# Attention output turned into the outgoing row by ScalarE and GpSimd instead of VectorE

### What is the reference?

```python
def reference(x, ctx_2048, L0_ffn_w_router, L0_ffn_w_fc, L0_ffn_w_proj):   # x, ctx: (32, 128, 512)
    def _L0_xattn_ref(q, k, v):                  # 8 heads
        qh = q.reshape(b * h, d // h, m)         # b = 32, h = 8, d // h = 16, m = 512
        kh, vh = ...                             # the same of k and v
        qk = jnp.einsum('bdm,bdn->bmn', qh, kh) * scale
        sm = jax.nn.softmax(qk, axis=-1)
        ret = jnp.einsum('bmn,bcn->bcm', sm, vh)
        return ret.reshape(b, c, m)
    def _L0_ffn_ref(x, w_router, w_fc, w_proj):  # 2 experts, hidden 2048
        x_flat = x.reshape(-1, dim)              # 4096 tokens
        probs = jax.nn.softmax(x_flat @ w_router.T, axis=-1)
        top_idx = jnp.argmax(probs, axis=-1)
        top_weight = jnp.take_along_axis(probs, top_idx[:, None], axis=1)[:, 0]
        h = jnp.einsum('nd,ehd->enh', x_flat, w_fc)
        a = jnp.square(jnp.where(h >= 0, h, 0.5 * h))
        expert_out = jnp.einsum('enh,edh->end', a, w_proj)
        mask = (top_idx[None, :] == jnp.arange(num_experts)[:, None]).astype(x.dtype)
        return jnp.einsum('end,en->nd', expert_out, mask * top_weight[None, :]).reshape(...)
    x = x + _L0_xattn_ref(_layernorm(x, axis=-1), ctx_2048, ctx_2048)
    x = x + _L0_ffn_ref(_layernorm(x, axis=-1), L0_ffn_w_router, L0_ffn_w_fc, L0_ffn_w_proj)
    return x
```

### What does the change do?

The turned attention output of step 2 is made in a bank of ScalarE's ring, not of VectorE's. ScalarE copies it into the row, GpSimd adds the residual there, and VectorE takes the row's statistics from step 4 on (before: from step 3 on), the router's difference and choice in step 5 (before: step 4). The rings' orders get 37 entries for ScalarE and 35 for VectorE (before: 36 each), so the bank now depends on the iteration as well. On GpSimd the power for the row comes after the query's low part, which no longer waits for the difference.

```diff
-        V_MORE = {0: 1, 2: 4, 4: 3, 6: 0}
-        A_MORE = {1: 1, 3: 4, 5: 1, 6: 2}
+        V_MORE = {0: 1, 4: 3, 6: 0}
+        A_MORE = {1: 1, 2: 4, 3: 4, 5: 1, 6: 2}
...
-            return v_bank[n % len(v_bank)], filled(V_ORDER, v_exists, it, n - len(v_bank) + 1)
+            return v_bank[(it * len(V_ORDER) + n) % len(v_bank)], filled(V_ORDER, v_exists, it, n - len(v_bank) + 1)
...
-            return a_bank[n % len(a_bank)], filled(A_ORDER, a_exists, it, n - len(a_bank) + 1)
+            return a_bank[(it * len(A_ORDER) + n) % len(a_bank)], filled(A_ORDER, a_exists, it, n - len(a_bank) + 1)
...
                     if it > 0:
-                        sp.wait_ge(v_read, v_through(it, 2, MORE))
+                        sp.wait_ge(summed, it)
                     sp.dma_start(x_res[:, :], x[it]).then_inc(res_loaded, 16)
...
                 if has(it - 1):
-                    power(row[:, last, M + 1:M + 2], row[:, last, M + 1:M + 2], ve2, mv2_done, ve2_done, rstd2_done, it - 1)
+                    pool.wait_ge(a_read, a_through(it, 2, MORE))
+                    pool.wait_ge(res_loaded, 16 * it)
+                    pool.tensor_tensor(row[:, last, 0:M], row[:, last, 0:M], x_res[:, :], ALU.add).then_inc(summed, 1)
                 if has(b):
                     pool.wait_ge(q_hi_done, b + 1)
-                    if has(it - 1):
-                        pool.wait_ge(ldiff_done, it)
                     pool.tensor_tensor(qparts[:, LO, :], qf[:, :], qparts[:, HI, :].bitcast(F32),
                                        ALU.subtract).then_inc(q_lo_done, 1)
+                if has(it - 1):
+                    power(row[:, last, M + 1:M + 2], row[:, last, M + 1:M + 2], ve2, mv2_done, ve2_done, rstd2_done, it - 1)
+                if has(it - 1):
+                    pool.wait_ge(ldiff_done, it)
...
                     exps(it, s, range(2, GH))
+                    if s == 2 and has(it - 1):
+                        move_row(it, it - 1, (r + 2) % RING)
...
+            def move_row(it, b, slot_r):
+
+                sc.wait_ge(a_filled, a_through(it, 2, MORE))
+                if b >= RING:
+                    sc.wait_ge(scattered, 16 * (b - RING + 1))
+                nc.scalar.activation(row[:, slot_r, 0:M], a_slot(it, 2, MORE)[0][:, :], ACT.Copy).then_inc(a_read, 1)
...
+                if s == 2:
+
+                    pe.wait_ge(v_read, v_through(it, 0, MORE))
+                    wait(pe, a_read, before)
+                    for k in range(NCH):
+                        last = nc.tensor.transpose(bank[:, k * P:(k + 1) * P], o_norm[:, k, :], ident[:, :])
+                    last.then_inc(a_filled, 1)
...
-            def residual(it, b, r):
-
-                dve.wait_ge(v_filled, v_through(it, 2, MORE))
-                dve.wait_ge(res_loaded, 16 * (b + 1))
-                if not isinstance(b, int) or b >= RING:
-                    dve.wait_ge(scattered, 16 * (b - RING + 1))
-                nc.vector.tensor_tensor(row[:, r, 0:M], v_slot(it, 2, MORE)[0][:, :], x_res[:, :],
-                                        ALU.add).then_inc(v_read, 1)
-
             def row_stats(it, b, r):
 
-                dve.wait_ge(v_read, v_through(it, 2, MORE))
+                dve.wait_ge(summed, b + 1)
...
                         if has(last):
-                            if (s, j) == (2, 4):
-                                residual(it, last, lr)
-                            if (s, j) == (3, 1):
+                            if (s, j) == (4, 0):
                                 row_stats(it, last, lr)
-                            if (s, j) == (3, 4):
+                            if (s, j) == (4, 2):
                                 row_moments(last, lr)
-                            if (s, j) == (4, 2):
+                            if (s, j) == (5, 0):
                                 difference(last, lr)
-                            if (s, j) == (4, 3):
+                            if (s, j) == (5, 2):
                                 choose(last, lr)
```

More of the change, by code:

```diff
@@ L217, in build_program @@
         rsum_done = [sem("rsum_done0"), sem("rsum_done1")]
+        summed = sem("summed")
         stats2_done, mv2_done, ve2_done, rstd2_done = (
@@ L292, in v_exists @@
         def v_exists(it, s, j):
-            return has(score_unit(it, s, j)[0]) if j < MORE else has(it + {0: -1, 2: -1, 4: 1, 6: 0}[s])
+            return has(score_unit(it, s, j)[0]) if j < MORE else has(it + {0: -1, 4: 1, 6: 0}[s])
         def a_exists(it, s, j):
-            return has(quad(it, s)[0]) if j < MORE else has(it + {1: 0, 3: 0, 5: 3, 6: -1}[s])
+            return has(quad(it, s)[0]) if j < MORE else has(it + {1: 0, 2: -1, 3: 0, 5: 3, 6: -1}[s])
         def filled(order, exists, it, place):
@@ L338, in a_slot @@
                     return drain_a_bank[n % size], a_through(*DRAIN_A[n - size])
-                users = [entry for k, entry in enumerate(A_ORDER) if k % len(a_bank) == n and entry[0] < LEAD]
+                users = [entry for k, entry in enumerate(A_ORDER) if ((NB - 2) * len(A_ORDER) + k) % len(a_bank) == n and entry[0] < LEAD]
                 return drain_a_bank[n], a_through(NB - 2, *users[-1]) if n < len(a_bank) else 0
             n = A_ORDER.index((s, j))
-            return a_bank[n % len(a_bank)], filled(A_ORDER, a_exists, it, n - len(a_bank) + 1)
+            return a_bank[(it * len(A_ORDER) + n) % len(a_bank)], filled(A_ORDER, a_exists, it, n - len(a_bank) + 1)
         def flip_of_quad(n):
@@ L976, in more_for_vector @@
                     transposed(o_sb[:, 1, :], bank, v_filled)
[L977 to L982, removed]
                 if s == 4:
```

### What did one profiled run look like?

One profiled execution on the slowest core, in us unless ns is written; L12 is line 12 of the kernel. 1 busy time (PEld: TensorE's weight loads), 2 busy tenths in 40 slices (PEclk: granted clock), 3 DMA queues, 4 the chain that ended last, 5 costly groups with the idle time before them and its releaser, 6 DMA issues. The chain is left out here.

```text
span 1605.3 us, 25174 instructions
## 1 busy us (share of the span) xinstructions
PE 1542.0 (96%) x8340; PEld 948.3 (59%) x8340; DVE 1009.3 (63%) x1887; ACT 930.8 (58%) x1752; POOL 437.1 (27%) x817
## 2 busy tenths in 40 slices
PE   5999999999999999999859999999999999999997
PEld 2444444444444444444338777888888888888885
DVE  7899999999999999999332133232333323233322
ACT  2789888888888888888823233333333333333332
POOL 4354555555455455454310010010101001010100
PEclk9999999999999999999979999999999999999999
DMA  4455554555665665674247766666666666666640
GB/s 152 148 170 177 188 189 159 199 186 190 226 209 177 215 214 180 207 232 129 87 158 291 290 225 210 205 210 210 210 210 201 218 186 208 211 210 184 215 136 27
DMA packets 156943, 306.93 MB, mean 191 GB/s; under 512 B 12240, under 2 KB 49104, under 8 KB 156048
## 3 DMA queue, kind: packets, MB, share of 16 engines
q1 hardware_dynamic: 151536, 288.21, 55.6%
q0 software_dynamic: 5280, 17.11, 2.7%
HBM read 202.18 MB, written 50.92 MB: 158 GB/s over the span
## 5 line engine op out<-in xcount | busy, mean ns | idle before, releaser
L1187 DVE TENSOR_REDUCE maxes<-v_bank 128x1 f32<-128x512 f32 x1024 | 633.8, 676 | 6.8 <-PE v_bank L913 5.4
L741 ACT ACTIVATE probs<-a_bank 128x512 f32<-128x512 f32 x1007 | 535.0, 605 | 92.7 <-PE a_bank L928 87.5
L913 PE MATMUL v_bank<-kst,qst 64*128 64x512 f32 x1024 | 403.2, 472 | 13.3 <-DMA qst<-pad_row 9.0
L928 PE MATMUL a_bank<-qst,kst 64*128 64x512 f32 x1007 | 370.8, 449 | 6.5 <-ACT probs L741 6.4
L928 PEld LDWEIGHTS a_bank<-qst,kst 64*128 64x128 f32 x1007 | 168.6, 185 | 288.2 <-ACT probs L741 187.9
L1337 DVE TENSOR_TENSOR leaky<-v_bank,half_h 128x512 f32<-128x512 f32 x132 | 91.3, 692 | 335.3 <-ACT half_h L847 335.3
L847 ACT ACTIVATE half_h<-v_bank 128x512 f32<-128x512 f32 x132 | 79.2, 600 | 379.8 <-PE v_bank L1074 333.8
L942 PE MATMUL o_bank<-probs,vt 128*32 128x512 f32 x2048 | 273.6, 606 | 5.7 <-ACT probs L741 5.0
L718 POOL DMA_INDIRECT out<-rows_in x33 | 34.7, 1051 | 748.1 <-DVE rows_in L1361 742.6
L1095 PE MATMUL a_bank<-w_buf,act_t 128*128 128x512 f32 x864 | 223.4, 397 | 0.0
L913 PEld LDWEIGHTS v_bank<-kst,qst 64*128 64x128 f32 x1024 | 176.3, 189 | 33.6 <-DVE maxes L1187 17.3
(11 more groups left out here) (133 smaller groups left out, 1478.2 us busy)
## 6 DMA issues: line engine op xcount, KB each, us to landing
w_buf<-up_t SPq DMA_DIRECT2D x120, 512.0 KB, 4.3
w_buf<-down_t SPq DMA_DIRECT2D x120, 512.0 KB, 4.2
kst<-kparts SPq DMA_DIRECT2D x96, 256.0 KB, 5.1
qst<-qparts SPq DMA_DIRECT2D x96, 256.0 KB
up_t<-w_parts SPq DMA_DIRECT2D x32, 512.0 KB, 3.9
down_t<-w_parts SPq DMA_DIRECT2D x32, 512.0 KB, 4.4
w_buf<-up_t SPq DMA_DIRECT2D x6, 2048.0 KB, 11.7
w_buf<-down_t SPq DMA_DIRECT2D x6, 2048.0 KB, 10.3
```

What stands on the lines that cost most here:

```text
L741: nc.scalar.activation(probs[:, q % 4, j, :], a_slot(it, s, j)[0][:, :], ACT.Exp, scale=SCALE).then_inc(a_read, 1)
L913: nc.tensor.matmul(bank[:, :], qst[top:top + HALF, slot, hp, c * P:(c + 1) * P], kst[top:top + HALF, slot, hp, :], start=True, stop=True). ...
L928: nc.tensor.matmul(bank[:, :], kst[top:top + HALF, slot, hp, c * P:(c + 1) * P], qst[top:top + HALF, slot, hp, :], start=True, stop=True). ...
L1187: nc.vector.reduce_max(maxes[:, score_slot(r, s), n:n + 1], v_slot(it, s, j)[0][:, :], AX.X).then_inc(v_read, 1)
```

### How long did it take before?

| what | value |
|---|---|
| median of 3 runs | 1609.73 us (1609.28 to 1612.34) |
| profiled execution | 1607.03 us, its span 1605.3 us |
| TensorE matmuls (PE) | 1542.0 us busy, 96% of the span |
| VectorE (DVE) | 1009.3 us, 63% |
| ScalarE (ACT) | 930.8 us, 58% |
| GpSimd (POOL) | 437.1 us, 27% |

### What happened to the run time?

Change in run time: +1.3%.

The changed kernel took 1631.1 us (median of 4 runs, 1629.29 to 1631.59), the kernel before 1609.79 us beside it: ratio 1.0127, 95% interval 1.0110 to 1.0145, 21.3 us slower.

What follows compares the result with a forecast made beforehand. The prediction took VectorE to bound the attention stage. A gain of 0.25 to 0.3 us in each of 31 iterations, 8 to 9 us, less about 1 us at the end, gave 1602 us, range 1592 to 1613.

Steps and rivals of the forecast that it cites:

- VectorE bounds the stage, and its addition is worth up to 0.62 us an iteration: Attention stage: VectorE is full, so taking the residual addition off it saves at most 19 us over some 31 iterations.
- The chain of ScalarE and TensorE has 0.94 us of room, so the copy still leaves 0.35 of it: Attention iteration: after a copy of 0.55 to 0.6 us, at least 0.35 of the 0.62 us is gained if work is even.
- The work isn't spread evenly, as the copy falls into the crowded steps 2 and 3: ScalarE's steps 2 and 3, with eight exponentials and five other wide operations: a further VectorE starvation of 0.1 us per iteration.
- the likeliest case: Attention stage: a gain of 0.25 to 0.3 us in each of 31 iterations, 8 to 9 us.
- the bad one: Steps 2 and 3 pass on the whole 0.6 us, VectorE can't catch up in 4 and 5: iteration 0.2 us longer, 1616 us.
- The tile's new bank and the later statistics were priced at nothing: Attention iteration: row statistics only move to later steps; no cost was given for them or the tile's bank.
- GpSimd has room (118 of 230 us busy): Attention stage: GpSimd can take the added tensor addition of about 1.28 us per iteration.
- The end: about 1 us was expected: End of the attention stage: the last row now passes through two engines, costing about 1 us.

Runs made afterwards that it cites:

- the small-copy kernel: The changed kernel with ScalarE's copy into the row cut to 8 of its 512 columns: 1622.47 us, ratio 1.0075 to the kernel before.

### Why was the prediction wrong?

**The main cause.** The attention iteration is set by the loop of ScalarE and TensorE: ScalarE takes the exponentials of a bank of scores, TensorE refills it and makes the products. The change put a wide copy where ScalarE has next to no idle time, and put the tile for it into ScalarE's ring of three banks. The undisturbed iteration (from one key copy of ScalarE to the next, where no transfer is waited for) grew from 23.66 to 24.19 us, 0.53 us, or 16.4 us over 31 iterations of the 21.3 us lost. Put together from single runs: VectorE's addition cut to 8 columns, -0.07 us (23.59); the tile in ScalarE's ring, with an 8-column copy, +0.20 (23.79); the later statistics with GpSimd's addition, +0.14 (23.93); the copy's 504 other columns, +0.26 (24.19). That the two engines form the loop is read from their waits for each other and from these runs. TensorE's matmuls fill the stage as well by the profile (227.7 of 230 us, with modelled ends), but its loads waited 73.9 us for ScalarE's exponentials in 300. No run shortened TensorE's own work, so how near that alone comes to the iteration's length stays open.

**VectorE bounds the stage, and its addition is worth up to 0.62 us an iteration: this step failed.** VectorE was 99% busy (228.58 of 230 us) and its maxima waited 0.7 us in 300. With the addition cut to 8 columns in the old kernel, the kernel took 1607.39 us for 1609.66, and the iteration fell by 0.07 us. VectorE was fed back to back, with its work only just as long as the loop beside it. The Trainium skill, in Perfetto Trace Analysis, section "Identifying the Most-Contended Engine", calls the engine of the highest occupancy the most contended and says to optimize it first; here the measurement decides against that, as the fullest engine gave 0.07 us back. The same page of the Trainium skill says, in its section "Optimization Strategies", that where the matmul engine idles for others, the engines that block the critical path are the ones to optimize. This case agrees: TensorE waited 73.9 us for ScalarE's exponentials and 12.0 for VectorE in 300 us, and 504 columns of ScalarE's copy were worth 0.26 us an iteration.

**The chain of ScalarE and TensorE has 0.94 us of room, so the copy still leaves 0.35 of it: this step failed.** The room was read from TensorE's waits for VectorE at its turned tiles. Those waits ran beside the loop and were hardly slack in it. With VectorE's addition cut to 8 columns they fell by 0.34 us an iteration, and the iteration by 0.07. With nothing but a spare 512-wide copy added in step 2 of the old kernel, the iteration grew by 0.27 us and the kernel took 1619.30 us for 1610.24. The real slack was about 0.23 us among the exponentials of step 3 and 0.06 further on. With the tile in the ring it was not there to be used: the full change loses the copy's whole 0.48 us on the way to the query's part and gets none of it back.

**The work isn't spread evenly, as the copy falls into the crowded steps 2 and 3: right in mechanism, and mis-sized.** The loss was put at 0.1 us an iteration in the likeliest case and at a net 0.2 in the bad one, which was to end at 1616 us, above the stated range of 1592 to 1613; it was a net 0.53, and 1631.1 us. That the place decides was shown with the same 512-wide copy in step 0, ahead of an exponential for which ScalarE sat idle 0.69 us: 1609.68 us, nothing lost, with ScalarE 5.1 us more busy in 240.

**The tile's new bank and the later statistics were priced at nothing: this failed too.** With only the tile moved to ScalarE's ring (8 columns copied, no addition on GpSimd, statistics in their old place) the kernel took 1614.20 us, and with only the later statistics in the old kernel 1612.76, for 1609.88 us of the old kernel. A turned tile takes one of three banks for a while, and TensorE, whose order is fixed, then comes late with the bank of the fourth exponential of step 3: ScalarE waits 0.2 us for it there, and the four exponentials take 2.40 us for 2.24. That the occupied bank is what delays TensorE is inferred from its fixed order, and not tested by itself.

**GpSimd has room (118 of 230 us busy): right for its load, wrong for its order.** Its addition of 1287 ns was as expected, and it is 127 of 230 us busy with it. But the router's difference now comes later by about half a step, GpSimd waits for it before the next values and the weights, and the weights' store stands before the key transfers in the issuing queue. ScalarE's waits for those transfers, one of 5 us at the start left out, grew from 0.6 to 5.1 us. With GpSimd's wait for the difference moved behind the weights they were gone and the kernel took 1628.27 us for 1631.10. It is a contributor and not the sole cause of such waits: the old kernel with VectorE's addition cut to 8 columns has 4.0 us of them.

**The end: about 1 us was expected.** This was right. From the last row shifts that VectorE computes in the attention stage (774.1 and 794.6 us) to the first turned token tile it is 47.4 us before and 48.7 after, 1.3 us more. The expert half took another 2.3 us in the profiled execution (652.5 to 654.8 us). In five-microsecond stretches TensorE's granted clock was 0.50 of full speed (1.2 of 2.4 GHz) from 845 to 850 us, 0.76 to 855 and 1.00 then, the last from 11.7 us behind the first token tile; before it was 0.64 from 825 to 830 and 1.00 then, 8.5 us behind it. A longer stretch at the lower level may carry part of the 2.3 us. The executions of the old kernel vary in the same way: beside the runs with a spare copy, four with a mean granted clock of 0.992 of full speed took 1605.91 to 1608.36 us, four with 0.989 took 1610.72 to 1612.83, and all four of the changed kernel had 0.989. So some 2 us of the 21.3 may belong to the clock; whether the change itself lowers it stays open. The parts seen in the two profiled executions, 24.0 us apart, are 16.4 (31 iterations), about 4 (disturbed iterations), 1.3 and 2.3 us.

### What carries over to other kernels?

An engine that is 99% busy is not for that reason the bound: in a pipeline fed through rings two loops can be equally long, so shrink the suspected operation alone and see what comes back before moving it anywhere. Look in the receiving engine's timeline for a gap that recurs in every iteration and put the work there; the same copy cost 0.27 us an iteration in a nearly gapless stretch and nothing in a 0.69 us gap. Count what else moves with it: the ring entry of its input, and each wait on an in-order engine behind which unrelated work stands.

### What did the runs show that was not expected?

- An 8-column copy of ScalarE out of PSUM takes 0.19 to 0.20 us by its record, but the next operation starts 0.06 us after its start (106.64 to 106.70), and the spare one of 8 columns, recorded with 0.22 to 0.23 us, cost nothing in each iteration of the old kernel (23.66 us). A 512-wide copy takes 0.60 to 0.67 us and holds the next one back by 0.48 to 0.52.
- Undisturbed iterations repeat to within 0.05 us (0.08 in the kernel with only the later statistics), so that effects of 0.07 us in 23.66 can be read from a trace where the median, with its interval of 0.1 to 0.2%, only just shows them.
- The disturbed iterations, with up to 1.6 us of waiting for key transfers, appear only from about 350 us on, where the loads of the experts' weights begin. They differ from kernel to kernel, and blur the medians by some us: the small-copy kernel's total came down by 8.6 us for an expected 31 x 0.26 = 8.1, but its waits for key transfers, the start's included, rose from 10.3 to 11.6 us.
